# A projection block and an attention block joined into one, with the first chunk's score maxima moved into the last projection chunk

## What was changed

`project` and `attend` become one function with one block. Semaphores are shared out anew, loads of x move from GpSimd's queue to SyncE's, the added row of ones is written for one k buffer at the start and copied to the other one later, and the first tile of each kind waits for its own weights alone. SBUF of the projection is laid over that of the attention; k, q and v of the first stages have buffers of their own. PSUM is laid over as well: in the last projection chunk four banks hold its tiles and four the maxima.

```diff
+        with ExitStack() as early:
+            w_raw = Rig(nc, early, "p0").sb("w_raw", [P, 3, KT, D])
+        kbuf = [rig.sb("kbuf0", [AUG, HG, L], F32R)]
+        qbuf = [rig.sb(f"qbuf{i}", [AUG, HG, CH], F32R) for i in range(3)]
+        vbuf = [rig.sb("vbuf0", [P, MT, P])]
...
+            tile = rig1.ps("tile", [P, BANKS, CH])
+            ss = rig1.ps("ss", [P, CH])
+            mod_ps = rig1.ps("mod_ps", [P, B, 4, KT])
...
         sT = rig.ps("sT", [P, 3, CH])
+        o_ps = rig.ps("o_ps", [P, CH])
         smax = rig.ps("smax", [P, MSLOTS, CH])
-        o_ps = rig.ps("o_ps", [P, CH])
...
             @block.sync
...
+                def load_x(c, par):
+                    sp.dma_start(xc[:, par, :, :], xT[:, c, :, :].rearrange("k p t -> p k t")
+                                 ).then_inc(x_in[par], 16)
+                load_x(0, 0)
+                sp.dma_start(ones_sq[:, :], ones_in[:, :]).then_inc(ones_sq_in, 16)
+                sp.dma_start(cond[:, :], cT[:, :]).then_inc(proj_in, 16)
+                sp.dma_start(bias[:, :, :, :], mod_bias[:, :, :, :]).then_inc(proj_in, 16)
+                sp.dma_start(mod_w[:, :, :], modT[:, :, :]).then_inc(proj_in, 16)
+                for j in range(3):
+                    sp.dma_start(w_raw[:, j, :, :], wT[j].rearrange("(k p) n -> p k n", p=P)
+                                 ).then_inc(weights_in[j], 16)
+                load_x(1, 1)
...
+                def project_chunk(c):
+                    if c + 2 < CHUNKS:
+                        sp.wait_ge(h_ready, c + 1)
+                        load_x(c + 2, c % 2)
+                    store(c)
...
+                for c in range(CPB):
+                    project_chunk(c)
+                all_stored(CPB - 1)
+                sp.wait_ge(weights_split, 3)
                 load_k(0, 0)
                 load_q(0)
...
                 for quarter in range(HG):
                     load_v(0, quarter)
-                send_rows(0, MAXES + 2)
+                for c in range(CPB, CHUNKS):
+                    project_chunk(c)
+                send_rows(0, MAXES)
+                all_stored(CHUNKS - 1)
...
             @block.scalar
...
+                act.wait_ge(x_in[0], 16)
+                act.activation(sq[:, :, :], xc[:, 0, :, :], ACT.Square).then_inc(sq_ready, 1)
+                root(0)
+                for j in range(2):
+                    weights_hi(j)
+                act.wait_ge(mod_ready, 1)
+                act.wait_ge(norm_step, NORM)
+                for k in range(KT):
+                    act.activation(xc[:, 0, k, :], xc[:, 0, k, :], ACT.Identity,
+                                   scale=mod[:, 0, 0, k:k + 1], bias=mod[:, 0, 1, k:k + 1]
+                                   ).then_inc(scaled, 1)
+                act.wait_ge(scaled, KT)
+                act.activation(h[:, 0, 0, :, :], xc[:, 0, :, :], ACT.Copy).then_inc(h_hi, 1)
+                weights_hi(2)
...
             @block.vector
...
-                for x in range(MAXES):
-                    reduce(x, x % MSLOTS, x)
-                negate(0, MAXES - 1)
...
+                for k in range(QKV):
+                    for x in range(AHEAD * k, min(AHEAD * (k + 1), MAXES)):
+                        reduce(x, x % MSLOTS, x)
+                    if k == QKV - 2:
+                        negate(0, MAXES - 1)
+                    if k == QKV - 1:
+                        copy_rows(0, MAXES, MAXES % MSLOTS)
+                        for x in range(4):
+                            reduce(MAXES + 1 + x, (MAXES + 1 + x) % MSLOTS, x)
+                    if k > 0:
+                        last_tile(k - 1)
+                last_tile(QKV - 1)
...
             @block.tensor
...
+                def last_chunk():
...
+                    for k in range(QKV):
...
+                        for kt in range(KT):
+                            mm = tile_part(c, 1, k, k % LAST_BANKS, kt)
+                            if kt == KT - 1:
+                                mm.then_inc(tile_ready, 1)
...
+                            if k == QKV - 1 and kt == 0:
+                                transpose_max(0, MAXES, MAXES % MSLOTS)
...
+                            elif kt < 3:
+                                for x in range(AHEAD * k + 2 * kt, min(AHEAD * k + 2 * kt + 2, MAXES)):
+                                    scores(0, x, x, x % MSLOTS)
+                    for x in range(4, EARLY):
+                        scores(1, x, MAXES + 1 + x, (MAXES + 1 + x) % MSLOTS)
+                last_chunk()
```

More of the change, by code:

```diff
@@ L354, in attend @@
         ident = rig.sb("ident", [P, P])
+        with ExitStack() as early:
+            rig1 = Rig(nc, early, "p1")
+            w_part = rig1.sb("w_part", [P, 2, 3, KT, D], F32R)
+            h = rig1.sb("h", [P, 2, 2, KT, CH], F32R)
+            out_qk = rig1.sb("out_qk", [P, SLOTS, 2, CH])
+            out_v = rig1.sb("out_v", [P, VSLOTS, D])
+            xc = rig1.sb("xc", [P, 2, KT, CH])
+            sq = rig1.sb("sq", [P, KT, CH])
+            rms = rig1.sb("rms", [P, CH])
+            inv = rig1.sb("inv", [P, CH])
+            mod_w = rig1.sb("mod_w", [P, 4, D])
+            cond = rig1.sb("cond", [P, B])
+            bias = rig1.sb("bias", [P, B, 4, KT])
+            gb = rig1.sb("gb", [P, 2, KT])
+            ones_sq = rig1.sb("ones_sq", [P, P])
+            tile = rig1.ps("tile", [P, BANKS, CH])
+            ss = rig1.ps("ss", [P, CH])
+            mod_ps = rig1.ps("mod_ps", [P, B, 4, KT])
@@ L355, in attend @@
+        prob = rig.sb("prob", [P, TILES, HG, CH])
+        pair_sum = rig.sb("pair_sum", [P, 2, HG, CH])
+        total = rig.sb("total", [P, 2, 2, HG, CH])
+        kbuf.append(rig.sb("kbuf1", [AUG, HG, L], F32R))
+        qbuf.append(rig.sb("qbuf3", [AUG, HG, CH], F32R))
+        vbuf.append(rig.sb("vbuf1", [P, MT, P]))
+        o_sb = rig.sb("o_sb", [P, 2, CH])
+        den_sb = rig.sb("den_sb", [P, CH])
         sT = rig.ps("sT", [P, 3, CH])
+        o_ps = rig.ps("o_ps", [P, CH])
         smax = rig.ps("smax", [P, MSLOTS, CH])
-        o_ps = rig.ps("o_ps", [P, CH])
+        proj_in = rig.sem("proj_in")
@@ new lines, in project_attend @@
+        ones_sq_in = rig.sem("ones_sq_in")
+        weights_in = [rig.sem(f"weights_in{j}") for j in range(3)]
+        scaled = rig.sem("scaled")
+        weight_hi = rig.sem("weight_hi")
+        weights_split = rig.sem("weights_split")
+        mod_sums = rig.sem("mod_sums")
+        mod_ready = rig.sem("mod_ready")
+        x_in = [rig.sem(f"x_in{i}") for i in range(2)]
+        sq_ready = rig.sem("sq_ready")
+        sq_halved = rig.sem("sq_halved")
+        sq_summed = rig.sem("sq_summed")
@@ L359, in attend @@
+        ss_ready = rig.sem("ss_ready")
+        rms_ready = rig.sem("rms_ready")
+        norm_step = rig.sem("norm_step")
+        h_hi = rig.sem("h_hi")
+        h_ready = rig.sem("h_ready")
+        tile_ready = rig.sem("tile_ready")
+        tile_hi = rig.sem("tile_hi")
+        tile_free = rig.sem("tile_free")
+        qk_stored = [rig.sem(f"qk_stored{i}") for i in range(SLOTS)]
+        v_stored = [rig.sem(f"v_stored{i}") for i in range(VSLOTS)]
         consts_in = rig.sem("consts_in")
-        k_ones = rig.sem("k_ones")
+        k_ones = [rig.sem(f"k_ones{i}") for i in range(2)]
@@ L480, in add_pair @@
+                pool.wait_ge(k_ones[0], 1)
                 def add_pair(c, j):
@@ L517, in _, with store, all_stored, load_k @@
                 normalize(STAGES - 1)
+            @block.sync
+            def _(sp):
+                for s in range(SLOTS):
+                    sp.sem_inc(qk_stored[s], 32)
+                for s in range(VSLOTS):
+                    sp.sem_inc(v_stored[s], 16)
+                def load_x(c, par):
[6 more added lines that the diff above has]
+                sp.dma_start(mod_w[:, :, :], modT[:, :, :]).then_inc(proj_in, 16)
+                for j in range(3):
+                    sp.dma_start(w_raw[:, j, :, :], wT[j].rearrange("(k p) n -> p k n", p=P)
+                                 ).then_inc(weights_in[j], 16)
+                load_x(1, 1)
+                def store(c):
+                    for k in range(QKV):
+                        sp.wait_ge(tile_free, c * QKV + BANKS + k + 1)
+                        if k < QK:
+                            for half in range(2):
+                                sp.dma_start(qk_scr[k % 2, half, k // 2, c // CPB, c % CPB, :, :],
+                                             out_qk[:, k % SLOTS, half, :]
+                                             ).then_inc(qk_stored[k % SLOTS], 16)
+                        else:
+                            j = k - QK
+                            sp.dma_start(v_scr[c // CPB, c % CPB * (CH // P) + j, :, :], out_v[:, j % VSLOTS, :]
+                                         ).then_inc(v_stored[j % VSLOTS], 16)
+                def project_chunk(c):
[3 more added lines that the diff above has]
+                    store(c)
+                def all_stored(c):
```

(261 more changed lines are left out.)

332 lines of the change are left out of this document (19 added, 313 removed).

## The program it belongs to

```python
def _tc_rmsnorm(x, t, gw, gb, bw, bb):
    g = (t @ gw.T + gb)[:, None, :]
    b = (t @ bw.T + bb)[:, None, :]
    inv_rms = jax.lax.rsqrt(jnp.mean(x * x, axis=-1, keepdims=True) + EPS)
    return g * x * inv_rms + b
...
q, k, v = (x @ W.T).reshape(B, L, H, dh) for W in (Wq, Wk, Wv)
p = softmax(einsum('bhld,bmhd->bhlm', q, k) / sqrt(dh))
o = einsum('bhlm,bmhd->blhd', p, v).reshape(B, L, D) @ Wo.T
...
x = x + _attention(_tc_rmsnorm(x, t, g1w, g1b, b1w, b1b), Wq, Wk, Wv, Wo)
return x + _swiglu(_tc_rmsnorm(x, t, g2w, g2b, b2w, b2b), gate_w, hid_w, out_w)
```

## The kernel as it stood

| what | value |
|---|---|
| time, median of 3 runs | 3246.49 us (3244.3 to 3247.24) |
| the profiled execution: time, span | 3247.62 us, 3245.9 us |
| TensorE matmul busy | 3075.3 us, 95% of the span |
| VectorE busy | 2047.8 us, 63% |
| ScalarE busy | 1400.7 us, 43% |
| GpSimd busy | 1623.8 us, 50% |
| granted TensorE clock, mean | 0.975 |
| TensorE busy from 340 to 360 us, granted clock | 2.87 us, 0.50 |
| VectorE's copy of a tile of q or k to its low part, mean of 64 | 689 ns |

### Profiler output for the unedited kernel

The page is one execution under the profiler, slowest core; times in us unless marked ns, Lnnn a source line. Parts: engine busy times, 40 slices in busy tenths (PEclk is TensorE's granted clock), DMA queues, the critical chain, the costliest instruction groups (busy, mean ns, idle before and its releaser), DMA issues. The chain is left out here.

```text
span 3245.9 us, 39631 instructions
## 1 busy us (share of the span) xinstructions
PE 3075.3 (95%) x14960; PEld 2041.0 (63%) x14960; DVE 2047.8 (63%) x2820; ACT 1400.7 (43%) x2501; POOL 1623.8 (50%) x540
## 2 busy tenths in 40 slices
PE   5999699999999999999999995799999988999999
PEld 4777355555555555555555542588888866888887
DVE  4554588888889889888888851843333356333332
ACT  2222076667667666666666663411111133111111
POOL 2000188888888888888888884321112112121110
PEclk9999599999999999999999997899999999999999
DMA  4544468888888888887888666010001030001001
GB/s 155 183 168 162 104 134 177 166 177 174 168 172 170 171 172 169 169 177 165 175 172 171 136 132 195 26 59 20 20 20 51 27 117 23 36 20 39 19 0 52
DMA packets 120953, 376.94 MB, mean 116 GB/s; under 512 B 11328, under 2 KB 28496, under 8 KB 94048
## 3 DMA queue, kind: packets, MB, share of 16 engines
q0 software_dynamic: 30064, 210.86, 31.4%
q1 hardware_dynamic: 90736, 164.02, 17.5%
HBM read 114.53 MB, written 58.72 MB: 53 GB/s over the span
## 5 line engine op out<-in xcount | busy, mean ns | idle before, releaser
L550 DVE TENSOR_REDUCE p_part<-p_smax 128x1 f32<-128x512 f32 x2048 | 1248.0, 681 | 144.6 <-PE p_smax L638 140.8
L536 ACT ACTIVATE p_prob<-p_sT 128x512 f32<-128x512 f32 x2048 | 1059.8, 602 | 534.9 <-PE p_sT L627 509.3
L493 POOL TENSOR_TENSOR p_pair_sum<-p_prob 128x2048 f32<-128x2048 f32 x192 | 899.8, 4687 | 76.6 <-ACT p_prob L536 46.1
L638 PE MATMUL p_smax<-p_kbuf,p_qbuf 96*128 96x512 f32 x2048 | 775.4, 424 | 37.1 <-DMA p_ones<-in_ones 30.4
L627 PE MATMUL p_sT<-p_qbuf,p_kbuf 97*128 97x512 f32 x2048 | 746.5, 405 | 10.4 <-ACT p_prob L536 10.0
L1076 PE MATMUL p_bank<-p_h,p_w_part 128*128 128x512 f32 x3072 | 720.4, 390 | 0.0
L1076 PEld LDWEIGHTS p_bank<-p_h,p_w_part 128*128 128x128 f32 x3072 | 577.1, 188 | 126.0
L638 PEld LDWEIGHTS p_smax<-p_kbuf,p_qbuf 96*128 96x128 f32 x2048 | 394.7, 193 | 326.3 <-DVE p_part L550 174.7
L627 PEld LDWEIGHTS p_sT<-p_qbuf,p_kbuf 97*128 97x128 f32 x2048 | 386.9, 189 | 180.1 <-ACT p_prob L536 121.5
L656 PE MATMUL p_o_ps<-p_prob,p_vbuf 128*32 128x512 f32 x4096 | 496.9, 603 | 0.0
L994 DVE TENSOR_TENSOR p_act_sb<-p_bank,p_act_sb 128x512 f32<-128x512 f32 x128 | 88.5, 692 | 561.0 <-ACT p_act_sb L905 561.0
(11 more groups left out here) (77 smaller groups left out, 1466.0 us busy)
## 6 DMA issues: line engine op xcount, KB each, us to landing
p_total<-p_pair_sum POOLq DMA_DIRECT2D x192, 1024.0 KB, 7.1
qk_scr<-p_out_qk SPq DMA_DIRECT2D x128, 256.0 KB, 2.2
p_kbuf<-qk_scr SPq DMA_DIRECT2D x96, 256.0 KB, 7.7
p_qbuf<-qk_scr SPq DMA_DIRECT2D x96, 256.0 KB, 7.5
p_scratch<-in_w_blocks SPq DMA_DIRECT2D x16, 1536.0 KB, 6.3
p_xc<-in_xT POOLq DMA_DIRECT2D x8, 1024.0 KB, 9.0
v_scr<-p_out_v SPq DMA_DIRECT2D x32, 256.0 KB, 2.2
p_vbuf<-v_scr SPq DMA_DIRECT2D x32, 256.0 KB, 8.7
```

Source lines behind the costliest of these rows:

```text
L493: pool.tensor_tensor(out, prob[:, at, :, :], prob[:, at + 1, :, :], ALU.add).then_inc(pair_added, 1)
L536: act.activation(prob[:, i % TILES, h, :], sT[:, s_bank(n), :], ACT.Exp, scale=SCALE).then_inc(exp_done, 1)
L550: dve.tensor_reduce(part[:, k // KC, k % KC:k % KC + 1], smax[:, slot, :], AX_X, ALU.max).then_inc(smax_free, 1)
L638: pe.matmul(smax[:, slot, :], qbuf[0:ROWS, c % 4, h, q * P:(q + 1) * P], kbuf[0:ROWS, c // CPB % 2, h, kc * CH:(kc + 1) * CH], start=True, ...
```

## Measured

New time over old: 0.9816, so faster.

The kernel takes 3185.22 us, median of 6 runs (3183.14 to 3188.8), against 3246.34 us of the kernel before, measured beside it: a ratio of 0.9816, 95% interval 0.9806 to 0.9826. It is 61.1 us faster. The profiled execution took 3184.06 us with a span of 3182.2 us.

What follows compares the result with a forecast made beforehand. The prediction took TensorE to bound the projection. It summed -17 us at the start, -52 at the join and +9 of idle time to -60 us, giving 3187 us, with a range of 3172 to 3205.

Steps and rivals of the forecast that it cites:

- The join: Last projection chunk's start to the first exponential: 112 us before, 60 us expected, so 52 us less.
- the coupling: In the last chunk, VectorE's reductions and copies and TensorE's products, tied through four slots, were expected to take 54 us.
- The start: Up to the first projection matmul: norm's root before the weights, no gain copy; near 27 us instead of 43.93, 17 less.
- the old gain copy: Before the first projection matmul: a tiny copy taking 4.25 us, which the change removes.
- The stall: Chunk 4: attention loads ahead of its stores on SyncE's queue, leaving some 9 us of TensorE idle time.
- The other side: Attention: buffer placement and shifted phase lengthen 32 stages by 2 us each, adding 64, ending near 3251 us; slower: chance 0.03.

## Review

### Why the prediction was right

The forecast was 3187 us, 60 us less than before; 3185.22 us were measured, 61.1 us less. **The main cause** is that the preparation of the first attention stage runs under the projection instead of behind it. Its 64 score maxima run beside the last chunk's tiles: with the maxima alone put back behind that chunk the kernel took 3209.95 us, 24.7 us more. The loads of k, q and v run beside an earlier chunk: with them put back too it took 3230.50 us, another 20.6 us. What is left, 16.2 us against 3246.65 us, goes with the new start and the shorter ordinary chunks, 14.3 and 6.5 us in the table; the 4.6 us between were not traced, but in that run's profile the stretch behind the first exponential was 4.4 us longer than before.

Term by term, in us, from the timelines of before and after:

| term | forecast | measured |
|---|---|---|
| start, to the first projection product | -17 | -14.3 |
| from the last chunk's start to the first exponential | -52 | -54.9 |
| stall where the loads stand ahead of the stores | +9 | +11.35 |
| the other projection chunks | 0 | -6.5 |
| everything after the first exponential | 0 | +0.6 |
| sum, in the span | -60 | -63.7 |

- **The join.** The forecast said that VectorE with 68 reductions and twelve copies, coupled through four slots, makes the last chunk 54 us long, and that 6 us follow. It was 49.8 us and 6.0. VectorE's own work was summed at 49 us, and the 5 us on top for the coupling were not needed: TensorE was busy for 49.73 of the 49.83 us, and VectorE for 47.77. Beside the tiles 68 small products added 16.7 us to the 33.1 us that the chunk takes without them, and 40.5 us of maxima behind it fell away (46.5 to 6.0 us). The forecast also put the chunk's start at 291.4 us, by dividing the projection by eight; it was at 292.96, so the stretch to be shortened was 110.7 us and not 112.
- **The start.** The forecast put the first product near 27 us; it came at 29.63. The forecast gave no sum for its 27, but one row is longer by about the difference: a multiplication by VectorE took 5.16 us, 2.29 before. It ran beside GpSimd's split of the weights in both kernels; before it began 0.10 us ahead of one of GpSimd's instructions, now it began inside one and ended 2.15 us behind it. The 4.25 us of the old gain copy were not work either: it ended at 37.58 us, when GpSimd's split ended at 37.55. With the old start put back alone the kernel took 3207.91 us, 22.7 us more, of which some 6.7 us come from GpSimd's row of ones, which lay on the norm's path in that run.
- **The stall.** The forecast said that loads of 27 us on SyncE's queue ahead of the stores leave some 9 us of idle time that slots and banks can't hide. It was 11.35 us, and the mechanism holds for the most part: with the loads issued by GpSimd instead 4.5 us of it were left and the kernel took 3178.81 us. That run also moved the loads in larger packets, so the order's share alone is not known.
- **What was left out.** The sum had no term for the pace of ordinary chunks, which became 6.5 us shorter in all. Some 2.8 us come from where the tensors lie in SBUF: the kernel before, with its projection tensors alone moved to the new places, did the first seven chunks in 246.22 instead of 249.03 us. Of the other 3.7 us, 2.8 lie in TensorE's waits for VectorE's squares, once in a chunk (7.1 us in that run, 4.3 after the change), and 1.0 in the first 24 products (8.13 against 7.15 us; with the new start they took 7.15 to 8.27 us in four executions). VectorE comes late to the squares where it has waited for stores of v, 26.7 us in five waits in that run and 1.5 us in one after the change. That those waits shrank because x is now loaded by SyncE's queue was not tried by itself.
- **The other side.** The feared longer attention stages did not come: 2842.3 us from the first exponential to the end before, 2842.9 after. In the profiles of the five other kernels that stretch took 2839.3 to 2846.7 us, so the 0.6 us is no difference.
- **Luck in the sum.** The start and the stall fell short by 5 us together, and the join and the pace gave 9 us more; the median moved 61.1 us where the profiled executions moved 63.7.

### What to carry to other kernels

Where a second phase begins with work that one engine does alone, look for the last stretch of the first phase in which that engine is idle, and put it there in pieces between the tiles: here 68 products cost 16.7 us and took 40.5 us off the path, while joining the two blocks gave 0.8 us by itself. Early loads cost time where their queue also carries the stores that free buffers, so count slots and banks against the time of the loads, or issue them from another queue. Before an engine's duration is carried over into a new order, look at what now runs beside it, and which of the two begins first.

### What the runs showed of the hardware

- VectorE and GpSimd held each other up, and in most rows the one that began first kept its own length. A multiplication of 128x2048 by VectorE that began 0.10 us ahead of GpSimd's split instruction took 2.29 us, and GpSimd's took 6.55 instead of 4.5. Begun inside one of GpSimd's, it took 5.16 us and ended 2.15 us behind it, and GpSimd's next took 6.56 us. In one execution with the same start it took 9.67 us: GpSimd's next instruction, begun while VectorE waited, went ahead of it at 4.50 us. The Trainium skill, GPSIMD Engine Reference, 1. Specifications, says that GpSimd's SBUF interfaces are shared with VectorE and contended by its instructions with two SBUF inputs; these rows agree, as the multiplication has two. Which of the two goes next no run here forecasts.
- Instructions of VectorE with one tensor as input were held up as well: the tiny gain copy took 4.25 us and ended 0.03 us after GpSimd's split, and four scalings that began with GpSimd's one-partition memset of 6.92 us took 8.56 us instead of 1.91, the first of them 7.20.
- The place of tensors in SBUF changes a product's duration: 394 ns against 389 ns for the same 96 products at the same clock. Which address does it was not tried.
- With the loads and stores of chunk 4 on one queue the stores wait for the loads. The Trainium skill, DMA: Bandwidth & Descriptors, Queues, rings and completion order, says that each transfer engine consumes a ring's descriptors in order; the fall of ScalarE's wait from 22.89 to 3.67 us on two queues agrees. But from 169 to 192 us the transfer engines were about as busy on one queue (0.90) as on two (0.93) and moved 197 against 300 GB/s. The loads went in larger packets from GpSimd's queue (5.42 MB in 1649 packets from 174 to 200 us, against 5.94 MB in 4393 on SyncE's alone), and stores ran between them; which of the two raises the rate stays open.
